# Window attention on 32-row and 32-column pieces of the array, with denominators from the exponentials' accumulators

## The chip, the cores and the metric

One core of one Trainium2 chip. The metric is the device time of one launch in microseconds (us); the lowest and the highest of the runs and their median are given below. Engines are called as the profile calls them: PE (TensorE matmuls), PEld (its weight loads), DVE (VectorE), ACT (ScalarE), POOL (GpSimd), SP (SyncE).

## What is computed

32 sequences of 512 tokens, 64 features, all float32. Token and position embedding; a layer norm; attention in windows of 128 positions, shifted by 64 (8 heads of 8 features, a bias by relative position, -100 across the seam in the last window of each sequence); a residual; a second layer norm; then a mixture of four experts whose gate is a graph-attention layer over 262,144 edges plus one self edge per node. Cut to the part that the change touches:

```python
q, k, v = split_heads(xw @ qkv_weight.T + qkv_bias)
attn = einsum('whqd,whkd->whqk', q * 8 ** -0.5, k) + bias + mask
attn = softmax(attn, axis=-1)
out = einsum('whqk,whkd->wqhd', attn, v).reshape(nw, 128, 64)
out = out @ proj_weight.T + proj_bias
```

## The kernel before

**Stages.** The work is 128 blocks (NB) of 128 tokens, which are also the windows. (1) DVE sorts the edges by destination with the help of PE and ACT transposes, until about 520 us. (2) The attention loop, `attend(n)` on each of DVE, ACT and PE, 128 steps and a few of ramp. (3) From the loop's node rows (`rows_sb`, 24 values per node) POOL gathers one row per edge, 2048 indirect DMAs of 128 rows, while DVE scans them and PE and ACT run the experts. (4) POOL gathers the ends of each node's edges, DVE makes the gates and mixes. POOL scatters part of the node rows during the loop (L322), the last 16 blocks' right behind it, and the gathers of stage 3 follow.

**What orders the loop.** There is no planner: each engine's instructions are written out by hand in the order of its own `attend(n)` (DVE L579, ACT L849, PE L953), and semaphores join them. An engine works its queue in order, so a wait holds all that stands behind it. In step n the scores of block n+1, the probabilities and outputs of block n, the projection of block n-1, and the key and query products of block n+2 are in flight.

**PE in step n, before.** Transpose of the normed block n+2 (L956). Scores of block n+1 (L963): the keys have been multiplied by a mask into `km`, 64 rows by 8 heads x 128 columns, one head's features each and zeros elsewhere, so two matmuls of 512 columns with the whole `qT` as weights give all eight heads. Each float32 matmul is two passes on PE, each with its weight load. Eight transposes of the probabilities (L968) into two banks. Keys and queries in one product (L974), values in another (L975). Transposes, projection and node products (L985, L987, L991), the last with 64 rows. Eight output matmuls (L997), each with weights of 128 columns: head h's eight value columns in their place, zeros elsewhere and ones in columns 64 to 71 for the denominator, all eight summed in `bank_o`; rows 64 to 127 of it hold each head's denominator eight times.

**DVE in step n, before.** Reciprocal of those 64 rows (L582), their product with the outputs (L587), node rows out (L585), the eight minima of bias minus scores, written to `ss` with an accumulator read each (L596), the normed block (L577, L569), the masked keys (L604), the residual (L620), the statistics of one incoming and one outgoing block (L613 to L627), and the reciprocal root of eight blocks' variances, spread in twelve parts over steps (`roots`).

**ACT in step n, before.** Values into `v_wide` (L854), `xT` (L857), the transposed probabilities out of PSUM in two halves (L861), exponentials of block n+1 in two halves of four heads (L846), `qT` between them (L866), `xT2` (L873).

Of the kernel before, what the change touches and what calls it, by code (L numbers as in the profile page):

```python
# [6 lines left out]
def lm_tower_kernel(nc, x, emb, qkv_w, proj_w, bias_rev, gat_t, w_gat, gat_rows, w1, w2, b2_rows, edges, pos_enc, consts, out):  # L7
    f32, bf16, i32 = mybir.dt.float32, mybir.dt.bfloat16, mybir.dt.int32
    ALU, ACT, AX = mybir.AluOpType, mybir.ActivationFunctionType, mybir.AxisListType
    P = 128  # L10
    SEQS, SEQ = x.shape
    D = emb.shape[1]
# [8 lines left out]
    ROW = 24  # L21
# [12 lines left out]
    LN = 8  # L34
    LAST = 2 * LN

    ctx = ExitStack()
    with ctx:
# [27 lines left out]
        sgn_lo, sgn_hi, lane, lane_row = (cst[:, 4 * P + k:4 * P + k + 1] for k in range(4))  # L66
        pe_sb = sb("pe_sb", [P, WIN, D])
        rb_sb = sb("rb_sb", [P, 2, NH, P])
        hmask = sb("hmask", [D, NH])
        qkvw_sb = sb("qkvw_sb", [P, 3 * D])  # L70
# [4 lines left out]
        wg_sb = sb("wg_sb", [D, ROW])  # L75
# [29 lines left out]
        stat = sb("stat", [P, 2, LN, 6])  # L105
        mv = sb("mv", [P, 5, LN, 2])
        rstd = sb("rstd", [P, 5, LN])
        root_t = sb("root_t", [P, EMAX])
        root_y = sb("root_y", [P, EMAX])
        xn = sb("xn", [P, D])  # L110
        xT = sb("xT", [P, P])
        qT = sb("qT", [P, P])
        late = sb("late", [P, 3200])
        v_wide = [late[:, k * 1088:(k + 1) * 1088].rearrange("p (h x) -> p h x", x=P + HD) for k in range(2)]
        v_mat = [late[:, k * 1088:k * 1088 + NH * P].rearrange("p (h x) -> p h x", x=P) for k in range(2)]
        km = late[:, 2176:3200].rearrange("p (h k) -> p h k", h=NH)
# [7 lines left out]
        rden = sb("rden", [D, P])  # L124
        oT = sb("oT", [P, P])
        xT2 = sb("xT2", [D + 1, WIN, P])
# [40 lines left out]
        def pb(name, banks):  # L167
# [7 lines left out]
        bank_q, bank_o = bank0, bank1  # L175
# [7 lines left out]
            emb_gathered xn_ready xT_mm xT_ready kq_mm km_ready q_ready v_ready s_mm nmin_ready probs pT_mm pT_ready o_mm oT_ready  # L183
            proj_mm resid_done xn2_ready xT2_mm xT2_ready gat_mm rows_ready rows_out
# [35 lines left out]
        consts_in = 13  # L220
        LANE_PHASES = range(12, 19)
        L3_STEP, ADDR_STEP = 31, 33
# [3 lines left out]
        def _(sp):  # L226
# [3 lines left out]
            for dst, src in ((cst[:, :], consts[0:P, :]), (pe_sb[:, :, :], pos_enc.rearrange("(w p) d -> p w d", p=P)),  # L230
                             (qkvw_sb[:, :], qkv_w), (projw_sb[:, :], proj_w), (w1_sb[:, :, :], w1.rearrange("e k n -> k e n")),
                             (w2_sb[:, :, :], w2.rearrange("e k n -> k e n")), (wg_sb[:, 0:16], w_gat),
                             (b2_sb[:, :, :].rearrange("p e d -> p (e d)"), b2_rows.to_broadcast([P, NX * D])),
                             (gat_sb[:, :], gat_t),
                             (gr_sb[:, :, :].rearrange("p a b -> p (a b)"), gat_rows.to_broadcast([P, 48])),
# [111 lines left out]
        def _(dve):  # L347
# [9 lines left out]
            for turned in (xT, oT):  # L357
                do(v.memset(turned[D:P, :], 0.0))
                v.memset(turned[D:D + 1, :], 1.0)
# [721 lines left out]
```

## Time and profile before

| | us |
|---|---|
| runs of the kernel, median of 3 | 4153.85 |
| lowest and highest | 4151.34 and 4865.46 |
| the profiled execution | 4154.59 |
| its span, first to last instruction | 4152.7 |
| mean granted TensorE clock over the span | 0.592 of 2.4 GHz |

Times of rows are of the profiled execution, so a sum made from them is set against 4154.59, not against the median. The span is what lies between its first and last instruction; 1.9 us lie around it. The rows are read as: line of the kernel, engine, operation, output <- inputs, partitions x elements, count, then busy us and mean ns of one.

### The profile page before, as it was taken

What the parts mean: (1) busy time and instruction counts of PE and PEld (TensorE: products, weight loads), DVE (VectorE), ACT (ScalarE), POOL (GpSimd) and SP (SyncE); (2) the same over time, 40 slices, a digit from 0 to 9 for tenths busy, and PEclk for the clock granted to TensorE, in tenths of its full rate; (3) what the DMA queues carried; (4) which work ended last, traced back from release to release, by engine and by line L of the source; (5) the groups of instructions that cost most, each with busy time, mean ns of one, the idle gap of its engine ahead of it and who ended that gap; (6) DMA issues with size and microseconds to landing.
All of it is one profiled execution on the core that took longest, in us unless ns stands there. A gap on an engine that the chain in (4) does not pass through costs nothing.

```text
span 4152.7 us, 25989 instructions
## 1 busy us (share of the span) xinstructions
PE 1299.4 (31%) x6585; PEld 962.5 (23%) x6585; DVE 1796.4 (43%) x6223; ACT 849.7 (20%) x2391; POOL 2487.7 (60%) x2567
## 2 busy tenths in 40 slices
PE   0022189999996112211211211121121122112000
PEld 0011167777784001100100110110010011001000
DVE  8999999999994112111211211111121121112157
ACT  0011057677773001000100100000010010001014
POOL 5630064211113777777777777777777777777573
PEclk6555589999997555555555555555555555555555
DMA  2000000000000111111111111111111111111223
GB/s 93 16 13 0 10 13 10 7 4 4 4 4 9 24 24 24 38 24 24 38 24 24 31 31 24 24 38 24 24 38 24 24 24 38 24 24 37 60 73 103
DMA packets 164186, 113.39 MB, mean 27 GB/s; under 512 B 80240, under 2 KB 156837, under 8 KB 163141
## 3 DMA queue, kind: packets, MB, share of 16 engines
q0 software_dynamic: 82016, 33.49, 6.2%
q1 hardware_dynamic: 82021, 78.24, 5.9%
q8 instruction: 54, 0.88, 0.1%
q14 instruction: 95, 0.78, 0.1%
HBM read 58.26 MB, written 53.29 MB: 27 GB/s over the span
## 4 chain that ended last, share of the span: by engine, by line
POOL 49%; DVE 19%; issue 17%; PE 14%; DMA 1%; ACT 0%; SPq 0%; DVEq 0%; POOLq 0%
POOL room L330 47%; DVE room L396 5%; DVE room L397 5%; PE bank L997 5%; PE four L963 4%; PE four L968 2%; POOL late L344 2%; DVE attn_room L596 1%; DVE late L604 1%; DVE rden L582 1%; PE bank L991 1%; PE bank L974 1%; DVE room L467 0%; PE bank L987 0%; PE bank L975 0%
## 5 line engine op out<-in xcount | busy, mean ns | idle before, releaser
L330 POOL DMA_INDIRECT room<-node_rows,src_i x2048 | 1943.6, 949 | 624.0 <-issue 624.0
L682 DVE TENSOR_TENSOR lg<-room 128x256 f32<-128x256 f32 x32 | 13.7, 427 | 2114.1 <-DMA room<-node_rows,src_i 2114.1
L1021 PE MATMUL bank<-xT,w_sb 65*128 65x512 f32 x256 | 230.2, 1081 | 2010.5 <-ACT xT L883 2010.5
L1021 PEld LDWEIGHTS bank<-xT,w_sb 65*128 65x128 f32 x256 | 78.2, 321 | 2126.6 <-ACT xT L883 2025.0
L888 ACT ACTIVATE four<-ex 128x256 f32<-128x256 f32 x32 | 12.4, 387 | 2264.4 <-DVE ex L696 2264.4
L322 POOL DMA_INDIRECT a_tab<-rows_sb,addr_i x128 | 122.8, 959 | 512.1 <-DVE rows_sb L585 395.7
L846 ACT ACTIVATE attn_room<-attn_room,nmin 128x128 f32<-128x128 f32 x1024 | 324.5, 392 | 13.2 <-DVE nmin L596 11.3
L316 POOL DMA_INDIRECT room<-dst_tab,s_i x128 | 121.5, 949 | 294.4 <-DVE s_i L479 252.9
L997 PE MATMUL bank<-prT,late 128*128 128x128 f32 x2048 | 264.4, 283 | 0.0
L963 PE MATMUL four<-late,qT 128*128 128x512 f32 x512 | 247.1, 605 | 2.9 <-DVE late L604 2.6
L997 PEld LDWEIGHTS bank<-prT,late 128*128 128x128 f32 x2048 | 240.7, 193 | 3.9
L1028 PEld LDWEIGHTS four<-w_sb,attn_room 128*128 128x128 f32 x1024 | 220.8, 332 | 89.3 <-ACT attn_room L886 89.3
L1028 PE MATMUL four<-w_sb,attn_room 128*128 128x64 f32 x1024 | 226.0, 422 | 39.8 <-DVE eo L714 38.4
L310 POOL DMA_INDIRECT h_sb<-in_emb,tok_i x128 | 168.2, 1314 | 106.1 <-DMA h_sb<-in_emb,tok_i 55.8
L396 DVE TENSOR_TENSOR room<-room 128x512 f32<-128x512 f32 (+1 forms) x269 | 225.2, 837 | 11.5 <-ACT room L840 0.8
L596 DVE CUSTOM_DVE_ANT_0 attn_room<-rb_sb,four 128x128 f32<-128x128 f32 x1024 | 221.6, 275 | 4.3 <-PE four L963 4.2
L397 DVE TENSOR_TENSOR room<-room 128x512 f32<-128x512 f32 (+1 forms) x269 | 222.9, 829 | 0.0
L861 ACT ACTIVATE prT<-four 128x512 f32<-128x512 f32 x256 | 139.1, 594 | 167.1 <-PE four L968 166.9
L604 DVE TENSOR_TENSOR late<-bank,hmask 64x1024 f32<-64x1024 f32 x128 | 154.7, 1209 | 1.2 <-PE bank L975 1.2
L344 POOL DMA_INDIRECT late<-scan_rows,end_i x128 | 128.5, 1004 | 42.1 <-issue 38.7
L968 PEld LDWEIGHTS four<-cst,attn_room 128*128 128x128 f32 x1024 | 119.9, 141 | 67.4 <-issue 66.7
L706 DVE TENSOR_TENSOR_SCAN room<-ex,room,four 128x64 f32<-128x64 f32 x496 | 132.5, 349 | 4.9 <-DVE bank L700 0.5
(259 smaller groups left out, 2357.4 us busy)
## 6 DMA issues: line engine op xcount, KB each, us to landing
room<-node_rows,src_i POOLq DMA_INDIRECT x2048
scan_rows<-room SPq DMA_DIRECT2D x32, 768.0 KB, 4.8
expert_out<-eo SPq DMA_DIRECT2D x32, 512.0 KB, 3.0
room<-expert_out SPq DMA_DIRECT2D x16, 1024.0 KB, 5.6
a_tab<-xn_all SPq DMA_DIRECT2D x4, 1024.0 KB, 7.4
room<-a_tab SPq DMA_DIRECT2D x32, 128.0 KB, 4.7
room<-in_edges SPq DMA_DIRECT2D x2, 1024.0 KB, 6.1
h_sb<-in_emb,tok_i POOLq DMA_INDIRECT x128, 2.5
```

Source lines behind the costliest of these rows:

```text
L330: gp.indirect_dma_start(nodes[:, c % 2, j, :], None, node_rows, bass.IndirectOffsetOnAxis(ap=src_i[:, c * C + j:c * C + j + 1], axis=0)).t ...
L344: gp.indirect_dma_start(end_rows[:, g % 2, b, :], None, scan_rows, bass.IndirectOffsetOnAxis(ap=end_i[:, at:at + 1], axis=0)).then_inc(end ...
L396: v.tensor_tensor(dst[0], src[0], src[1], ALU.min)
L397: return v.tensor_tensor(dst[1], src[0], src[1], ALU.max)
L596: last = v.tensor_tensor_reduce(out=ss[:, h, :], in0=rb_sb[:, mask, h, :], in1=s_ps[half][:, (h % 4) * P:(h % 4 + 1) * P], scale=1.0, scal ...
L604: v.tensor_tensor(km[0:D, :, :], bank_q[0:D, 0:P].rearrange("p (a k) -> p a k", a=1).to_broadcast([D, NH, P]), hmask[:, :].rearrange("p (h ...
L846: last = a.activation(pr[:, h, :], ss[:, h, :], ACT.Exp, bias=nmin[:, h:h + 1], scale=-1.0)
L963: t.matmul(s_ps[half], qT[:, :], km[:, 4 * half:4 * half + 4, :], start=True, stop=True).then_inc(S["s_mm"], 1)
L968: last = t.transpose(p_ps[half][:, (h % 4) * P:(h % 4 + 1) * P], pr[:, h, :], ident)
L997: last = t.matmul(bank_o[:, 0:P], v_mat[n % 2][:, h, :], prT[:, h, :], start=h == 0, stop=h == NH - 1)
L1021: t.matmul(hid_ps[e % 2][:, :], w1_sb[:, e, :], xT2[:, :, :], start=True, stop=True).then_inc(S["hid_mm"], 1)
L1028: last = t.matmul(p_ps[e // 2][:, col:col + D], hh[:, e, k * P:(k + 1) * P], w2_sb[:, e, :], start=True, stop=True)
```

## The change

Everything is in the attention loop and the layer norms about it:

- Scores. Queries and keys are laid out (by the host, in the weights' columns) so that row group i of 32 partitions holds heads i and i+4, eight rows each. The keys become `kx`, 128 rows by two masked copies. Four matmuls, each on 32 rows with 256 columns, write heads i and i+4 into bank `quarter[i]`.
- Outputs. Head h's values are weights of 32 columns; its output goes to partitions 32 (h mod 4) onwards of `bank_o`, heads 4 to 7 added onto heads 0 to 3. The second half of block n-1's outputs is placed behind the scores of step n.
- Denominators. The exponentials have an accumulator output (`den`); DVE takes the reciprocal of 128x8, lays it out in `rdx` (128x128), PE transposes it, DVE copies it to `rden`.
- Queries, keys and values are three products; both halves of the transposed probabilities go through one bank.
- Node products and `xT2` are done for two blocks in every second step, on 128 rows instead of 64.
- Layer norm by eight blocks at a time (`norms`): mean, centring, square, sum, root in twelve parts and application, one instruction in most slots of a step.
- The address computation is moved by a few steps, the third level is in four parts, and the node rows of the last 16 blocks go out in two halves.

```diff
+        qx = sb("qx", [P, P])
+        kx = sb("kx", [P, 2, P])
+        wg_sb = sb("wg_sb", [P, ROW])
+        xT2 = sb("xT2", [P, WIN, P])
+        score = [quarter[h % 4][:, h // 4 * P:(h // 4 + 1) * P] for h in range(NH)]
...
 (DVE)
             def attend(n):
-                    inverse = do.mark(v.reciprocal(rden[:, :], bank_o[D:P, 0:P]))
-                    v.tensor_tensor(oT[0:D, :], bank_o[0:D, 0:P], rden[:, :], ALU.mult).then_inc(S["oT_ready"], 1)
+                if 0 <= n - 1 < NB:
+                    dve.wait_ge(S["rdT_mm"], n)
+                    v.tensor_copy(rden, bank_y[:, 0:P]).then_inc(S["rdT_kept"], 1)
+                norms(n, 0)
                 if 0 <= n + 1 < NB:
+                    dve.wait_ge(S["s_mm"], n + 2)
+                for half in range(2):
...
+                    if half == 0 and 0 <= n - 1 < NB:
+                        dve.wait_ge(S["o_mm"], n)
+                        dve.wait_ge(S["rdT_kept"], n)
+                        v.tensor_tensor(oT[:, :], bank_o[:, 0:P], rden, ALU.mult).then_inc(S["oT_ready"], 1)
+                    if half == 0:
+                        norms(n, 1)
+                norms(n, 2)
-                    v.tensor_tensor(km[0:D, :, :], bank_q[0:D, 0:P] ... , hmask ... ALU.mult).then_inc(S["km_ready"], 1)
+                    v.tensor_tensor(kx[:, :, :], bank_x[:, 0:P].rearrange("p (a k) -> p a k", a=1).to_broadcast([P, 2, P]),
+                                    wide(head_mask).to_broadcast([P, 2, P]), ALU.mult).then_inc(S["k_ready"], 1)
+                if 0 <= n < NB:
+                    do(v.reciprocal(rd8, den[n % 2]))
+                norms(n, 3)
+                if 0 <= n < NB:
+                    v.tensor_copy(rdx[:, 2 * HD:2 * HD + 1], rd8[:, 0:1])
+                    v.tensor_copy(rdx ... , rd8 ...).then_inc(S["rdx_ready"], 1)
...
 (ACT)
+            def turned(n, half):
+                act.wait_ge(S["pT_mm"], 2 * n + half + 1)
+                a.activation(prT[:, 4 * half:4 * half + 4, :], bank_t[:, :].rearrange("p (h k) -> p h k", h=4), ACT.Copy).then_inc(S["pT_ready"], 1)
+
             def attend(n):
...
+                if 0 <= n < NB:
+                    turned(n, 0)
                 if 0 <= n + 1 < NB:
                     exps(n + 1, 0)
+                if 0 <= n < NB:
+                    if n:
+                        act.wait_ge(S["o_mm"], n)
+                    turned(n, 1)
+                if 0 <= n + 2 < NB:
+                    act.wait_ge(S["k_ready"], n + 3)
+                    if n >= -1:
+                        act.wait_ge(S["s_mm"], n + 2)
+                    a.activation(qx[:, :], bank_x[:, P:2 * P], ACT.Copy).then_inc(S["q_ready"], 1)
+                    a.activation(v_put[(n + 2) % 3], bank_x[:, 2 * P:2 * P + D] ... , ACT.Copy).then_inc(S["v_ready"], 1)
                 if 0 <= n + 1 < NB:
                     exps(n + 1, 1)
+                if n + 3 < NB:
+                    act.wait_ge(S["xT_mm"], n + 4)
+                    a.activation(xT[0:D, :], bank_x[0:D, 320:320 + P], ACT.Copy).then_inc(S["xT_ready"], 1)
...
 (PE)
+            def outputs(n, half):
+                pe.wait_ge(S["pT_ready"], 2 * n + half + 1)
+                for h in range(4 * half, 4 * half + 4):
+                    part = slice(32 * (h % 4), 32 * (h % 4) + 32)
+                    last = t.matmul(bank_o[part, 0:P], v_tile[n % 3][:, h, :], prT[:, h, :], start=half == 0, stop=half == 1)
+                if half:
+                    last.then_inc(S["o_mm"], 1)
+
             def attend(n):
                 if 0 <= n + 1 < NB:
+                    pe.wait_ge(S["k_ready"], n + 2)
                     pe.wait_ge(S["q_ready"], n + 2)
                     if n >= 0:
                         pe.wait_ge(S["nmin_ready"], 2 * n + 2)
+                    for i in range(4):
+                        rows = slice(32 * i, 32 * i + 32)
+                        last = t.matmul(quarter[i][:, 0:2 * P], qx[rows, :], kx[rows, :, :], start=True, stop=True)
+                    last.then_inc(S["s_mm"], 1)
+                if 0 <= n - 1 < NB:
+                    outputs(n - 1, 1)
                 if 0 <= n < NB:
+                    turn(n, 0)
...
+                    for k in range(2):
+                        t.matmul(bank_x[:, k * P:(k + 1) * P], qkvw_sb[:, k * P:(k + 1) * P], xT[:, :], start=True, stop=True)
+                    t.matmul(bank_x[:, 2 * P:2 * P + D], xT[:, :], qkvw_sb[:, 2 * P:2 * P + D], start=True, stop=True).then_inc(S["kqv_mm"], 1)
...
+                    t.matmul(bank_y[:, P:P + D], oT[:, :], projw_sb[:, :], start=True, stop=True).then_inc(S["proj_mm"], 1)
                 if 0 <= n < NB:
                     pe.wait_ge(S["v_ready"], n + 1)
+                    outputs(n, 0)
+                    turn(n, 1)
+                if n + 3 < NB:
+                    pe.wait_ge(S["xn_ready"], ((n + 3) // OCT + 1) * OCT)
+                    if n > -3:
+                        pe.wait_ge(S["v_ready"], n + 3)
+                    t.transpose(bank_x[0:D, 320:320 + P], xn_all[:, n + 3, :], ident).then_inc(S["xT_mm"], 1)
...
+                    pe.wait_ge(S["rdx_ready"], n + 1)
+                    t.transpose(bank_y[:, 0:P], rdx, ident).then_inc(S["rdT_mm"], 1)
```

The helper `norms(n, k)` is called with k = 0 to 4 at five places of DVE's step: ahead of the minima, behind the first four of them, ahead of the masked keys, behind the reciprocal, and at the end. By n mod 8 it holds: positions (0, 1), mean (0, 3), centring (1, 1), square (1, 3) and sum (2, 3) of the octet two ahead; mean (2, 1), centring (3, 1), square (3, 3) and sum (4, 0) of the octet behind; the twelve root parts for both in steps 4 to 7; the two applications at (7, 2) and (7, 4). `turn(n, half)` waits for the exponentials' half and for the last copy out of the bank, and transposes four heads into `bank_t`.

## Rows read from the trace of the kernel before

**Rows 1.** The page's slices, 40 of the span, in tenths; each is 103.8 us.

```profile
PE   0022189999996112211211211121121122112000
...
DVE  8999999999994112111211211111121121112157
...
PEclk6555589999997555555555555555555555555555
```

**Rows 2.** Windows: busy us of PE, PEld, DVE, ACT, POOL; then granted clock, DMA.

```profile
1000.00:1100.00 100.00, 100.00 (x669) 80.20 (x668) 98.14 (x529) 74.68 (x248) 15.32 (x16) 1.00 0.03 4
...
1600.00:2600.00 1000.00, 181.29 (x528) 118.34 (x528) 158.97 (x528) 73.89 (x108) 757.17 (x798) 0.50 0.13 27
```

**Rows 3.** Chain of waits through one step: start us, us, what.

```profile
1208.70 0.11 PE bank L956
1208.81 1.72 PE four L963 x4
1210.53 0.87 PE four L968 x8
1211.40 0.22 PE bank L974 x2
1211.62 0.17 PE bank L975 x2
1211.79 0.11 PE bank L985
1211.90 0.17 PE bank L987 x2
1212.07 0.33 PE bank L991 x2
1212.40 1.98 PE bank L997 x16
```

**Rows 4.** Timeline of the same step: start us, us, engine, line, instructions.

```profile
1210.36 1.04 PE L968 MATMUL four<-cst,attn_room 128*128 128x128 f32 x8
...
1211.00 1.09 ACT L861 ACTIVATE prT<-four 128x512 f32<-128x512 f32 x2 [1.41 <-PE four L968]
...
1211.97 1.27 ACT L846 ACTIVATE attn_room<-attn_room,nmin 128x128 f32<-128x128 f32 x4
...
1213.26 0.27 ACT L866 ACTIVATE qT<-bank 64x128 f32<-64x128 f32 x1
...
1213.44 1.26 ACT L846 ACTIVATE attn_room<-attn_room,nmin 128x128 f32<-128x128 f32 x4
...
1214.91 0.20 ACT L854 ACTIVATE late<-bank 128x64 f32<-128x64 f32 x1
```

**Rows 5.** Groups of the loop, 540 to 1290 us: busy us, mean ns, idle before.

```profile
L596 DVE CUSTOM_DVE_ANT_0 attn_room<-rb_sb,four 128x128 f32<-128x128 f32 x1024 | 221.6, 275 | 4.3 <-PE four L963 4.2
L604 DVE TENSOR_TENSOR late<-bank,hmask 64x1024 f32<-64x1024 f32 x128 | 154.7, 1209 | 1.2 <-PE bank L975 1.2
...
L582 DVE RECIPROCAL rden<-bank 64x128 f32<-64x128 f32 x128 | 122.7, 959 | 10.3 <-PE bank L997 6.4
...
L596 DVE DVE_READ_ACCUMULATOR2_ANT nmin<- 128x1 f32 x1024 | 76.7, 75 | 0.0
...
L530 DVE TENSOR_TENSOR root_t<-rstd 128x8 f32<-128x8 f32 x87 | 11.0, 150 | 0.0
```

**Rows 6.** Groups behind the loop, 1290 to 4153 us, for prices by form.

```profile
L714 DVE TENSOR_TENSOR eo<-four,b_sb 128x256 f32<-128x256 f32 x128 | 45.3, 416 | 7.4 <-DVE room L706 7.2
...
L779 DVE TENSOR_TENSOR attn_room<-attn_room,gr_sb 128x512 f32<-128x512 f32 x1 | 0.7, 692 | 0.0
...
L807 DVE RECIPROCAL g<-g 128x16 f32<-128x16 f32 x1 | 0.3, 253 | 0.0
...
L893 ACT ACTIVATE fix_e<-fix_e 128x8 f32<-128x8 f32 x1 | 0.2, 209 | 10.6 <-DVE fix_e L745 10.6
```

More of the change, by code:

```diff
@@ L356, in _ @@
             v.memset(dummy[:, 20:24], -BIG)
[L357 to L359 removed]
+            do(v.memset(xT[D:P, :], 0.0))
+            v.memset(xT[D:D + 1, :], 1.0)
+            do(v.memset(xT2[D:P, :, :], 0.0))
             v.memset(xT2[D:D + 1, :, :], 1.0)
             do(v.memset(late[:, :], 0.0))
[L362 to L364 removed]
+            for k in range(3):
+                v.memset(v_tile[k][:, 0:1, 2 * HD:2 * HD + 1], 1.0)
+            v.memset(ln_var[:, :], 1.0)
             dve.wait_ge(S["const_loaded"], 16 * consts_in)
@@ L641, in _ @@
+                norms(n, 4)
+            dve.wait_ge(S["a0_zeroed"], 64)
+            do(positions(0, 2 * OCT))
+            for k in range(2):
+                do(ln_mean(k, k))
+                do(ln_center(k, k))
+                do(ln_square(k))
+                do(ln_spread(k))
+            for part in range(12):
+                do(ln_root(part))
+            for k in range(2):
+                ln_apply(k, k).then_inc(S["xn_ready"], OCT)
             for n in range(-2, NB + 1):
                 attend(n)
-                if L3_STEP <= n < L3_STEP + 2:
+                if L3_STEP <= n < L3_STEP + NG:
@@ L858, in attend @@
+                if m >= 0 and m % 2 == 0 and m < NB - LAST:
+                    act.wait_ge(S["xT2_mm"], m + 2)
+                    act.wait_ge(S["rdT_kept"], n)
+                    a.activation(xT2[0:D, m % WIN:m % WIN + 2, :], bank_y[0:D, 192:192 + 2 * P].rearrange("p (w k) -> p w k", k=P), ACT.Copy).then_inc(S["xT2_ready"], 2)
                 if 0 <= n < NB:
-                    for half in range(2):
-                        act.wait_ge(S["pT_mm"], 2 * n + half + 1)
-                        a.activation(prT[:, 4 * half:4 * half + 4, :], p_ps[half].rearrange("p (h k) -> p h k", h=4), ACT.Copy).then_inc(S["pT_ready"], 1)
+                    turned(n, 0)
@@ L876, in _ @@
+            for n in range(-3, NB):
                 attend(n)
@@ L961, in attend @@
                         pe.wait_ge(S["nmin_ready"], 2 * n + 2)
-                    for half in range(2):
-                        t.matmul(s_ps[half], qT[:, :], km[:, 4 * half:4 * half + 4, :], start=True, stop=True).then_inc(S["s_mm"], 1)
-                if 0 <= n < NB:
-                    for half in range(2):
-                        pe.wait_ge(S["probs"], 2 * n + half + 1)
-                        for h in range(4 * half, 4 * half + 4):
-                            last = t.transpose(p_ps[half][:, (h % 4) * P:(h % 4 + 1) * P], pr[:, h, :], ident)
-                        last.then_inc(S["pT_mm"], 1)
@@ new lines, in attend @@
+                m = n - LAST - 1
+                gat = m >= 0 and m % 2 == 0 and m < NB - LAST
+                if 0 <= n - 1 < NB:
+                    pe.wait_ge(S["oT_ready"], n)
+                    if gat:
+                        pe.wait_ge(S["xT2_ready"], m + 2)
+                        for k in range(2):
+                            t.matmul(bank_y[:, 448 + k * ROW:448 + (k + 1) * ROW], xT2[:, m % WIN + k, :], wg_sb[:, :], start=True, stop=True).then_inc(S["gat_mm"], 1)
+                    t.matmul(bank_y[:, P:P + D], oT[:, :], projw_sb[:, :], start=True, stop=True).then_inc(S["proj_mm"], 1)
@@ L1001, in _ @@
+            for n in range(-3, NB + 1):
                 attend(n)
```

345 lines of the change are left out of this document (166 added, 179 removed).

## The prediction

> **What bounds the kernel now.** First the page's slices: TensorE's clock stands at 9 tenths from about 620 to 1250 us, the only stretch in which PE and DVE both stand at 9; before it DVE alone does [rows 1]. The windows put numbers to it: in 1000 to 1100 us PE is busy 100.00, DVE 98.14, ACT 74.68 of 100 us at a granted clock of 1.00 (the 2.4 GHz level); in 1600 to 2600 us POOL has 757 of 1000 us and the clock is 0.50 (1.2 GHz) [rows 2]. The change touches only the attention loop in the first of these, 128 steps of it from 544 to about 1286 us. Gathers on POOL (2048 of them) start when its last rows are out, so what a step gains or loses goes into the end one for one; nothing else of the 2,860 us behind it changes.
>
> The chain of waits through one step then shows PE following itself without a gap: from 1208.70 to 1214.38 us, 5.69 us a step, of which the scores take 1.72, the sixteen output matmuls 1.98, eight transposes 0.87 and the small products the rest [rows 3]. (The chain counts from the modelled ends; starts lie some 0.16 us earlier.) DVE has 2% to spare, so a gain needs both engines relieved.
>
> **The change part by part.** *DVE.* Two costs shrink: the masked key copy of 64x1024, 1.21 us, becomes one of 128x256 (the nearest row, 0.42), and the reciprocal of 64x128 from PSUM, 0.96, becomes one of 128x8 (0.25 at 128x16) [rows 5, 6]. Layer norm goes from some ten small instructions a step to 11 of 512 elements and 12 small ones in eight steps: at 0.69 and 0.15, less the 0.07 by which independent instructions overlap (the minima last 275 ns and start 208 apart), 11 x 0.62 + 12 x 0.08 = 7.8, or 1.0 a step [rows 5, 6]. With eight minima at 0.208 apart (1.67), oT 0.20, key copy 0.34, reciprocal 0.20, rdx 0.30, the copy of the turned reciprocals 0.20, residual and rows 0.25, I get about 4.2 us a step in place of 5.6 (0.98 x 5.69). DVE ceases to be the bound by its sum.
>
> *ACT.* Copies and exponentials stay: 0.747 x 5.69 = 4.25 us a step [rows 2]. New are eight accumulator reads behind the exponentials. No row shows one on ACT. Lower end: nothing; on DVE the read behind each minimum lasts 75 ns [rows 5], but minimum and read together take 208, of which 128 elements are some 138 (256 more cost 276 ns in rows 6), so the read adds next to nothing. Upper end: the 209 ns of the shortest ACT row [rows 6], 8 x 0.209 = 1.7 us. I take 0.075 each (by DVE's row; it is also what a copy of 128 columns occupies beyond its elements: qT to the next instruction is 0.18), 0.6 a step, so 4.85; the ends are 4.25 and 5.9.
>
> *PE.* Fixed pieces, from rows 3: four transposes 0.44; q and k apart, and v, 0.22 + 0.22 + 0.17 = 0.61; projection and node product 0.17 + 0.33 = 0.50 (the latter now two blocks every second step: the same sum). The scores become four matmuls of 32 rows by 256 columns, each in two passes as every f32 product here (L963 x4 for two matmuls). Four passes of 512 took 1.72, so eight of 256 one after another are 1.72 too, and with four pieces side by side two passes, 0.43. An output half is eight passes of 128: one after another 8 x 0.107 = 0.86, side by side 0.21. No row shows such pieces, so these are the ends: S from 0.43 to 1.72, O from 0.21 to 0.86. I take two at a time, S = 0.86, O = 0.43: the two passes of one piece have to follow each other, and in program order only the second of one and the first of the next are neighbours that differ; it is also the pace of the transposes, which each carry a weight load of 128 columns (0.109 apart, eight are 0.87).
>
> Changes of the shape of the array are new: five a step. The nearest row is the 64-row product L991, whose two passes of 24 columns take 0.33 against the 0.17 of the 128-row projection ahead of it [rows 3]: 0.16 for going in and out. I take 0.05 each, 0.25 a step; ends 0 and 1.4 (below).
>
> *The waits.* This decides more than the sums. PE's order ends each step with second transposes (turn(n,1)), then xT(n+3), which waits for v_ready of the same ACT step, and everything of the next step, scores first, stands behind it in PE's queue. ACT writes that v only after it has copied the second transposes out, then q, then v. PE therefore stands still each step. Lengths [rows 4]: from the first of four transposes to ACT's copy, 1210.36 to 1211.00, is 0.64; copy to next instruction 0.49 (two copies, then the exponentials at 1211.97); q 0.18; v 0.20 and 0.05 to hand it over: 0.92. Then xT with its weight load exposed 0.22, on average one transpose of xT2 0.11, the new transpose of the reciprocals 0.11: 0.44.
>
> One round of this loop: 0.44 + 0.61 + 0.50 + 0.64 + 0.92 + 0.44 + 0.25 = 3.80, plus S + 2 O = 1.72, is 5.52 us. Is another engine later? ACT: scores seen at 1.08 (S, 0.17 of pipeline, 0.05), first minima done at 1.99, first copy from 2.03 to 2.52, four exponentials of 0.395 to 4.10; the second transposes are ready for it at 4.11. It just holds. DVE, in the four of eight steps with a 512-element instruction in each half: scores seen to the reciprocals laid out, 0.84 + 0.20 + 0.60 + 0.84 + 0.34 + 0.20 + 0.60 + 0.30 = 3.92, plus 0.25 for their transpose and 1.08, 5.25. Under 5.52.
>
> Ahead of the loop the layer norm of 16 blocks gets eight octet instructions at 0.69 [rows 6], 5.5 us, in place of 32 small ones for the statistics at about 0.15, 4.8; behind it half of the last 16 blocks' rows are handed to POOL ahead of the other half. I count 0 for the two, and 3 us either way as their ends. Loads of constants and memsets lie ahead of the sort, whose start they don't move.
>
> Sum, against the profiled execution's own 4154.6 us (span 4152.7 and 1.9 around it; the median of the runs is 4153.9, so the same): 128 x (5.52 - 5.69) = -22, so 4133 us: no change that a measurement with a bound of 2% (83 us, or 0.65 us a step) can tell.
>
> **The rivals.**
> *All four pieces run together.* S + 2 O = 0.86, the loop 4.66; then DVE (0.43 + 0.22 + 3.92 + 0.25 = 4.82) and ACT (4.85) hold it at about 4.9 to 4.95: -97, 4058 us. For it: distinct rows, columns and banks. Against: the order of the passes. The Trainium skill (TensorE: Matmul & The Clock Gate, Part 3, Measured speedup vs the span model) has 3.07 times for four 32-row pieces and 2.38 for three 32-column ones; as an estimate from that page S = 0.56, O = 0.36, a loop of 5.08 and 4077 us. No run here shows it yet.
>
> *One piece at a time*, which is also the change not doing what it says. S + 2 O = 3.44, loop 7.24: +198, 4353 us. It is slower from S + 2 O above 2.54. For it: every f32 pass in the trace follows the last on PE. Against: nothing in rows.
>
> *Each change of shape empties the array.* Eight transposes are busy 1.04 us [rows 4] for 0.87 of the chain: 0.17 of pipeline, and with it a weight load of 0.11 that can't run ahead, 0.28 each, 1.4 a step in place of 0.25: loop 6.67, +125, 4280 us, slower. Against it is L991's 0.16 for two. The Trainium skill states this as a rule (TensorEngine Tiling (Array Packing), Key Properties: changing the mode drains the engine); the trace has it only for 64 rows, and small.
>
> *ACT becomes the bound.* At 0.209 a read the first four exponentials end at 4.62 and the step is 5.52 + 0.5 = 6.03: +44, 4198 us. Against: nothing but DVE's row.
>
> **How the numbers follow.** Two at a time 0.34 (4090 to 4180 by itself); together 0.24; one at a time 0.12; emptied array 0.12; ACT 0.13; the rest 0.05. The predicted time is 4133 us. The range of 8 in 10 is 4055 to 4250: it takes in the second, the ACT case and half of the emptied array. Faster by over 2% is most of the second and a little of the first, 0.24; slower by over 2% is one at a time and most of the emptied array, 0.22; within 2% 0.54.
>
> **What would show it.** A step of about 5.5 us between s_mm and s_mm; PE idle some 1.2 us a step at the xT transpose, released by ACT's v copy; DVE under 80% in the loop; score matmuls whose eight starts span 0.75 us (0.2: together; 1.5: one at a time); ACT reads of 75 ns. If the chain of waits there runs through exponentials, or the idle time stands before the first output or transpose after a piece, the ACT or the emptied-array case holds, and the forecast is wrong; so it is if the granted clock of the loop is not near 1.00.

## The result and the profile after

The changed kernel takes 4113.0 us (median of 4 runs, 4111.2 to 4115.7) against 4153.9 before: a ratio of 0.9904, 95% interval 0.9885 to 0.9923. It is 41 us faster, by less than 2%. The forecast was 4133 us, within 2%, range 4055 to 4250. The profiled execution took 4111.15 us with a span of 4109.3. The 4865.46 us in the table of the kernel before is one execution in a slower state of the chip; only fast executions are compared here, and 4153.9 is the median of the other three.

The page's slices (40 of the span, 102.7 us each) stand against [rows 1]:

```profile
PE   0021167777773122112112211211121121112000
...
DVE  8999977877761121112112111211111121112157
ACT  0011058888881010001000000100000010001014
...
PEclk6555589999995555555555555555555555555555
```

PE has fallen from 9 tenths to 7 and DVE from 9 to 7 or 8 in the loop, while ACT stands at 8, the fullest of the three. The window of the loop at 1000 to 1100 us (us busy of PE, PEld, DVE, ACT, POOL, then granted clock) stands against [rows 2]:

```profile
1000.00:1100.00 100.00, 78.74 (x826) 56.08 (x825) 75.68 (x487) 87.27 (x395) 19.45 (x19) 0.97 0.03 5
```

PE 78.74, DVE 75.68, ACT 87.27 of 100 us, where they had been 100.00, 98.14 and 74.68. No engine is full any more. The granted clock is 0.97 and not 1.00; that is taken up below.

The chain of waits through a step (start us, us, what) stands against [rows 3]:

```profile
1001.69 0.48 ACT prT L901
1002.17 0.16 ACT qx L921
1002.33 0.12 ACT late L922
...
1002.59 0.27 PE bank L1059
...
1003.11 0.11 PE bank L1071
1003.22 0.64 PE four L1031 x8
1003.87 0.36 PE bank L1019 x8
1004.22 0.59 PE bank L1012 x4
1004.81 0.45 PE bank L1040 x4
```

It is read downward: ACT's second copy of probabilities (L901), q and v (L921, L922), then PE's xT transpose (L1059), the turned reciprocals (L1071), scores (L1031) in 0.64 us, the output half (L1019) in 0.36, four transposes (L1012) in 0.59, the products (L1040). Left out behind them are three more lines of products, the other half (0.36) and again transposes (0.60), after which ACT's copy, q and v follow. That is the round that the prediction wrote down. Before, the chain had been PE alone.

The groups of the loop (busy us, mean ns, idle before and its releaser) show the wait and the new reads:

```profile
L896 ACT ACTIVATE attn_room<-attn_room,nmin 128x128 f32<-128x128 f32 x1024 | 396.3, 396 | 2.8 <-DVE nmin L642 2.8
...
L896 ACT ACTIVATION_READ_ACCUMULATOR attn_room<-attn_room,nmin 128x1 f32 x1024 | 200.7, 196 | 0.0
...
L654 DVE TENSOR_TENSOR kx<-bank,cst 128x256 f32<-128x256 f32 x128 | 53.4, 418 | 5.5 <-PE bank L1041 5.1
...
L1059 PE MATMUL bank<-cst,xn_all 128*64 128x128 f32 x127 | 34.7, 273 | 151.6 <-ACT late L922 151.6
...
L659 DVE RECIPROCAL late<-late 128x8 f32<-128x8 f32 x128 | 24.4, 191 | 0.7 <-ACT attn_room L896 0.7
```

PE stood idle 151.6 us in 127 steps, 1.19 a step, for ACT's v ahead of L1059. The masked key copy takes 418 ns in place of 1209 and the reciprocal 191 in place of 959 [rows 5]. A read of ACT's accumulator is a row of 196 ns. The starts of ACT's instructions (timeline, start us, us, engine, line) say what of that is occupied:

```profile
1000.06 0.39 ACT L896 ACTIVATE attn_room<-attn_room,nmin 128x128 f32<-128x128 f32 x1
...
1000.35 0.19 ACT L896 ACTIVATION_READ_ACCUMULATOR attn_room<-attn_room,nmin 128x1 f32 x1
1000.44 0.39 ACT L896 ACTIVATE attn_room<-attn_room,nmin 128x128 f32<-128x128 f32 x1
```

Exponentials start 0.385 us apart (1000.06, 1000.44 and so on), each with its read 0.29 behind its start. Before, four of them lasted 1.27 [rows 4], so with 392 ns for the last they were 0.293 apart. The read adds 0.092, half of its row.

Where the time went, between the two profiled executions (43.4 us by their spans): the first scores start 2.9 us later than before (546.99 against 544.13), ahead of which the layer norm of the first 16 blocks is now by octets; the last scores of the loop start 38.3 us sooner (1238.44 against 1276.74); from there to POOL's first gather it is 3.0 us shorter (47.4 against 50.4); the rest is 2.1 us shorter. The starts of scores lie 5.444 us apart on average, against 5.769, so the loop gives 127 x 0.325 = 41 us. The 3.0 us can't be put down to the last rows' being out sooner: the versions below share that code, and the same stretch is 46.9 to 51.4 us in them.

### The profile page after: what moved, and what is told of

It reads as the page before. It is cut to its first block, busy times and chain, and to the rows that moved or that the text cites. A ratio compares the mean times of both kernels' runs of the same rounds, so it can differ in the third digit from the quotient of the medians.

```text
span 4109.3 us, 28789 instructions
## 1 busy us (share of the span) xinstructions
PE 1112.5 (27%) x7481; PEld 767.7 (19%) x7481; DVE 1605.2 (39%) x5778; ACT 917.4 (22%) x3359; POOL 2493.3 (61%) x2567
## 4 chain that ended last, share of the span: by engine, by line
POOL 50%; issue 18%; PE 8%; ACT 3%; DVE 3%; DMA 0%; ACTq 0%; DVEq 0%; SPq 0%; POOLq 0%
POOL room L335 47%; PE bank L1012 2%; POOL late L349 2%; PE four L1031 1%; PE bank L1019 1%; ACT attn_room L896 1%; ACT prT L901 1%; PE bank L1040 1%; PE bank L1059 1%; ACT qx L921 0%; PE bank L1049 0%; POOL a_tab L327 0%; PE bank L1050 0%; DVE room L869 0%; ACT room L959 0%
## 5 line engine op out<-in xcount | busy, mean ns | idle before, releaser
L896 ACT ACTIVATE attn_room<-attn_room,nmin 128x128 f32<-128x128 f32 x1024 | 396.3, 396 | 2.8 <-DVE nmin L642 2.8
L642 DVE CUSTOM_DVE_ANT_0 attn_room<-rb_sb,four 128x128 f32<-128x128 f32 x1024 | 232.0, 281 | 46.3 <-PE four L1031 46.3
L896 ACT ACTIVATION_READ_ACCUMULATOR attn_room<-attn_room,nmin 128x1 f32 x1024 | 200.7, 196 | 0.0
L1012 PE MATMUL bank<-cst,attn_room 128*128 128x128 f32 x1024 | 173.7, 294 | 0.0
L901 ACT ACTIVATE prT<-bank 128x512 f32<-128x512 f32 x256 | 151.6, 592 | 86.5 <-PE bank L1012 85.4
L1012 PEld LDWEIGHTS bank<-cst,attn_room 128*128 128x128 f32 x1024 | 111.0, 144 | 53.3 <-issue 39.9
L982 PE MATMUL four<-cst,room 128*128 128x128 f32 x112 | 27.2, 424 | 338.5 <-DVEq L430 186.2
L1019 PE MATMUL bank<-prT,late 128*32 128x128 f32 x2048 | 111.6, 290 | 1.0 <-ACT prT L901 0.9
```

The lines of the kernel that those rows point to most:

```text
L642: last = v.tensor_tensor_reduce(out=ss[:, h, :], in0=rb_sb[:, mask, h, :], in1=score[h], scale=1.0, scalar=3.0e38, op0=ALU.add, op1=ALU.mi ...
L896: last = a.activation(pr[:, h, :], ss[:, h, :], ACT.Exp, bias=nmin[:, h:h + 1], scale=-1.0, accum_out=den[n % 2][:, h:h + 1])
L901: a.activation(prT[:, 4 * half:4 * half + 4, :], bank_t[:, :].rearrange("p (h k) -> p h k", h=4), ACT.Copy).then_inc(S["pT_ready"], 1)
L1012: last = t.transpose(bank_t[:, (h % 4) * P:(h % 4 + 1) * P], pr[:, h, :], ident)
L1019: last = t.matmul(bank_o[part, 0:P], v_tile[n % 3][:, h, :], prT[:, h, :], start=half == 0, stop=half == 1)
```

## The experiments

All are edits of the changed kernel, and "the changed kernel" is its 4113.0 us. Steps are distances from one block's score matmuls to the next block's, read off the timeline; an undisturbed step is one that no stretch of halved clock touches. The kernel before ran beside each group of experiments, with medians of 4152.5, 4152.1 and 4157.4 us, so a difference of medians between groups can be some 5 us off; the ratios in brackets are to the kernel before of the same group.

**Without the reads.** Is ACT, at 87%, the bound?

```diff
+            v.memset(late[:, 816:832], 1.0)
...
-                    last = a.activation(pr[:, h, :], ss[:, h, :], ACT.Exp, bias=nmin[:, h:h + 1], scale=-1.0, accum_out=den[n % 2][:, h:h + 1])
+                    last = a.activation(pr[:, h, :], ss[:, h, :], ACT.Exp, bias=nmin[:, h:h + 1], scale=-1.0)
```

> The changed kernel with the exponentials' accumulator outputs left out (the denominators are a constant 1, so the outputs are not normalized); everything else stays, the reciprocal and its transpose too. Theory A (the step is a round through PE's queue and ACT's copy, q and v; ACT's four exponentials decide only in every other step, where the second copy follows them without a wait, and PE's second transposes are ready 0.29 us sooner): 0.29 us off every second step, 128 x 0.15 = 19 us less than the changed kernel's 4113, 4094 us. Theory B (ACT's occupancy is the bound, it is 87% busy in the loop): exponentials start 0.385 us apart with the read and were 0.293 before it, 8 x 0.092 = 0.74 a step, 94 us less, 4019 us. Theory C (reads are free): 4113 us.

4104.3 us (0.9883 of the kernel before, 0.9866 to 0.9899): 9 us less, where 19 and 94 were expected. Windows, as above:

```profile
900.00:1200.00 300.00, 238.14 (x2481) 169.38 (x2484) 221.86 (x1447) 226.38 (x746) 57.33 (x56) 0.97 0.03 4
```

ACT falls to 226 of 300 us and the time barely moves: its occupancy is not the bound, theory B falls. Theory A got half of its 19 us: steps of 5.26 became 5.12 in two of eight, where 0.29 off every second one was expected, and the others stayed at 5.29 and 5.37. The stretches of halved clock (last section) went from 11 to 13, which gives back about 4 us. Between first and last scores the profiled execution, the slowest of the four, is only 1.1 us shorter.

**Scores on 128 rows.** Do the 32-row pieces run beside each other?

```diff
-   t.matmul(quarter[i][:, 0:2 * P], qx[rows, :], kx[rows, :, :], start=True, stop=True)
+   t.matmul(quarter[i][:, 0:2 * P], qx[:, :], kx[:, :, :], start=True, stop=True)
```

> The changed kernel with each of the four score matmuls on all 128 rows instead of 32 (same count, columns and banks; the sums mix four heads, so the scores are not the reference's). Theory A (the pieces run beside each other and the scores stand on the loop's path): from 0.65 us to 8 passes of 0.215, 1.72 a step, +1.07, and two changes of shape less (-0.1): 128 x 0.97 = 124 us more than 4113, 4237 us; the step about 6.3 us. Rival (PE has slack, ACT is the bound): the 1.3 us that PE stands idle a step take it in, 4113 to 4130 us.

4261.1 us (1.0264, 1.0247 to 1.0281): 148 more, against 124. The undisturbed step is 6.41 to 6.45 where it was 5.26 to 5.37. PE's timeline:

```profile
999.75 0.30 PE L1070 MATMUL bank<-cst,late 128*128 128x128 f32 x1
999.89 1.95 PE L1030 MATMUL four<-kx,qx 128*128 128x256 f32 x8
1001.77 0.43 PE L1019 MATMUL bank<-prT,late 128*32 128x128 f32 x8
```

And the same place in the changed kernel:

```profile
1002.95 0.27 PE L1071 MATMUL bank<-cst,late 128*128 128x128 f32 x1
1003.15 0.71 PE L1031 MATMUL four<-kx,qx 32*128 32x256 f32 x8
1003.80 0.43 PE L1019 MATMUL bank<-prT,late 128*32 128x128 f32 x8
1004.15 0.66 PE L1012 MATMUL bank<-cst,attn_room 128*128 128x128 f32 x4
1004.65 0.61 PE L1040 MATMUL bank<-xT,qkvw_sb 128*128 128x128 f32 x4
```

From the first score pass to the next instruction it is 1.88 us on 128 rows; with pieces, 1003.15 to 1003.80, it is 0.65. Pieces are 2.9 times as fast, and nearly all of it is in the step (+1.15 on average; 0.09 of the 1.23 is saved ahead of the scores, where a change of shape goes): PE's idle 1.2 us hides nothing, because it waits for ACT behind work of its own.

**Outputs on 128 columns.**

```diff
-   t.matmul(bank_o[part, 0:P], v_tile[n % 3][:, h, :], prT[:, h, :], start=half == 0, stop=half == 1)
+   t.matmul(bank_o[:, 0:P], late[:, n % 3 * 272 + half * P:n % 3 * 272 + half * P + P], prT[:, h, :], start=h == 0, stop=h == NH - 1)
```

> The changed kernel with each output matmul's weights 128 columns wide and all eight summed in the whole bank, as the kernel before had them (each probability block then meets four heads' values, so the outputs are not the reference's). Theory A: each half from 0.36 us to 8 x 0.12 = 0.96, +1.2 a step, less some 0.3 for four changes of shape that go: +0.9, in the steps that ACT decides 0.3 of it lies in its slack: 128 x 0.75 = 96 us more than 4113, 4209 us. Rival (PE has slack of 1.3 us): 4113 to 4130 us.

4218.4 us (1.0159, 1.0143 to 1.0176): 105 more, against 96. In PE's timeline:

```profile
1004.58 0.30 PE L1070 MATMUL bank<-cst,late 128*128 128x128 f32 x1
1004.81 0.71 PE L1030 MATMUL four<-kx,qx 32*128 32x256 f32 x8
1005.45 1.16 PE L1018 MATMUL bank<-prT,late 128*128 128x128 f32 x8
1006.45 0.60 PE L1012 MATMUL bank<-cst,attn_room 128*128 128x128 f32 x4
1006.88 0.61 PE L1039 MATMUL bank<-xT,qkvw_sb 128*128 128x128 f32 x4
```

The output half behind the scores is 1.00 us from its first pass to the transposes, the other 0.95 to 0.97, and both were 0.36; the step is 6.25 and 6.39. No stretch of this loop has the clock halved, which takes some 15 us off what the passes add.

**Both.**

```diff
-   t.matmul(bank_o[part, 0:P], v_tile[n % 3][:, h, :], prT[:, h, :], start=half == 0, stop=half == 1)
+   t.matmul(bank_o[:, 0:P], late[:, n % 3 * 272 + half * P:n % 3 * 272 + half * P + P], prT[:, h, :], start=h == 0, stop=h == NH - 1)
...
-   t.matmul(quarter[i][:, 0:2 * P], qx[rows, :], kx[rows, :, :], start=True, stop=True)
+   t.matmul(quarter[i][:, 0:2 * P], qx[:, :], kx[:, :, :], start=True, stop=True)
```

> The changed kernel with scores on 128 rows and outputs on 128 columns together (the two earlier edits; the outputs are not the reference's). If the two add, 4113 + 148 + 105 = 4366 us, the step about 7.3, and with no 32-row or 32-column piece left the granted clock stays at 1.00 in the loop, which takes some 14 us back: 4352. If PE's idle time hides part of either, less: 4300.

4342.9 us (1.0445, 1.0428 to 1.0463); steps of 7.20 and 7.27. The two would add to 148 + 105 = 253 and give 230. The clock explains little of that: the version with 128-column outputs already had no halved stretch in its loop. The undisturbed step is 1.91 longer, and the two alone make 1.11 + 0.98 = 2.10. The 0.19 that are missing lie between the scores and the end of the output half behind them, where the last change of shape is gone too; PE's timeline:

```profile
999.91 1.95 PE L1029 MATMUL four<-kx,qx 128*128 128x256 f32 x8
1001.70 1.05 PE L1018 MATMUL bank<-prT,late 128*128 128x128 f32 x8
```

From the scores to the outputs it is 1.79 where it was 1.88 with scores on 128 rows alone, and that output half takes 0.89 where it took 1.00. Without either kind of piece the change would be 4% slower than the kernel before: the padding of queries and keys to 128 columns, the reciprocals' transpose and the round through ACT are what comes with it; no run separates them.

**Node products on 64 rows.** What does a change of shape cost?

```diff
-   t.matmul(bank_y[...], xT2[:, m % WIN + k, :], wg_sb[:, :], start=True, stop=True)
+   t.matmul(bank_y[...], xT2[0:D, m % WIN + k, :], wg_sb[0:D, :], start=True, stop=True)
```

> The changed kernel with the node products on 64 rows, as the kernel before had them, instead of 128. If a change of the array's shape costs what L991 showed before (0.16 us for in and out), every second step gets 0.16 longer where PE decides: 64 x 0.16 = 10 us more than 4113, 4123 us. If it empties the array and exposes a load (0.28 each), 64 x 0.56 = 36 us more, 4149. If only 32-column pieces cost, 4113.

4133.4 us (0.9958, 0.9944 to 0.9972): 20 more, between the two. Steps with node products are 5.61 in place of 5.37, so in and out together cost 0.24 us (56 steps, 13 us); the rest is the clock, halved in 17 stretches instead of 11. PE's timeline here, then the changed kernel's:

```profile
1018.68 0.34 PE L1041 MATMUL bank<-qkvw_sb,xT 128*128 128x64 f32 x2
1018.94 0.62 PE L1049 MATMUL bank<-wg_sb,xT 64*128 64x24 f32 x4
1019.49 0.43 PE L1050 MATMUL bank<-projw_sb,oT 128*128 128x64 f32 x2
1019.86 0.43 PE L1019 MATMUL bank<-prT,late 128*32 128x128 f32 x8
```

```profile
1005.09 0.33 PE L1041 MATMUL bank<-qkvw_sb,xT 128*128 128x64 f32 x2
1005.26 0.58 PE L1049 MATMUL bank<-wg_sb,xT 128*128 128x24 f32 x4
1005.68 0.41 PE L1050 MATMUL bank<-projw_sb,oT 128*128 128x64 f32 x2
1006.03 0.43 PE L1019 MATMUL bank<-prT,late 128*32 128x128 f32 x8
```

From the value product to the node product it is 0.26 against 0.17, from there to the projection 0.55 against 0.42: the change shows on both sides of the 64-row passes, 0.09 and 0.13, and 0.02 more behind the projection. The same is to be seen around the 32-column pieces. From the start of an output half's last pass to the first transpose the trace has 0.20 us, and 0.11 in the version with 128 columns; the four transposes then take 0.50 from first start to the next product (1004.15 to 1004.65), and 0.43 there (1006.45 to 1006.88). Means over the loop are 0.49 and 0.44, so such a change costs 0.09 ahead and 0.05 behind, 0.15 in all, twice a step.

**Filling PE's idle time.** Why is the granted clock 0.97?

```diff
                     turn(n, 1)
+                    if n + 1 < NB:
+                        pe.wait_ge(S["nmin_ready"], 2 * n + 4)
+                        for k in range(4):
+                            t.matmul(quarter[k][:, 3 * P:4 * P], ones, flip, start=True, stop=True)
```

> The changed kernel with four matmuls of 128x128 by 128 columns (eight passes, 0.86 us) added where PE stands idle for ACT's v; their output is not used. The trace after shows the clock granted at 0.50 for ten short stretches of the loop, each making a step 1.3 us longer, and the version with 128-column outputs shows none. Theory D (how much of the array works decides the grant): the stretches vanish, 10 x 1.35 = 14 us less, 4099 us, though PE does more. Rival (the stretches come by time, or from idle gaps elsewhere): they stay, 4113 us or a little more.

4096.6 us (0.9865, 0.9848 to 0.9881): 16 less with eight more passes on PE a step. Windows of the changed kernel, then of this one:

```profile
700.00:1220.00 520.00, 405.94 (x4243) 289.36 (x4242) 389.34 (x2500) 450.55 (x2029) 104.41 (x104) 0.96 0.03 5
```

```profile
700.00:1220.00 520.00, 491.09 (x5122) 378.00 (x5119) 398.38 (x2564) 459.73 (x2073) 107.76 (x107) 1.00 0.03 5
```

PE works 491 of 520 us instead of 406, and the clock is 1.00 instead of 0.96; of the eleven stretches of halved clock in the loop (ten in this window) one is left. The undisturbed steps are the same, 5.26 and 5.37, so the work added lies wholly in idle time. From first to last scores the loop takes 679.5 us instead of 691.4: 12 of the 16 us are the stretches', and the other 4 lie outside the loop or in the spread between groups.

**The second output half in PE's idle time.**

```diff
-                if 0 <= n - 1 < NB:
-                    outputs(n - 1, 1)
...
                     turn(n, 1)
+                    outputs(n, 1)
```

> The changed kernel with the second output half of a block not behind the next scores but directly behind its own second transposes, where PE stands idle about 1.3 us for ACT's v. Theory A: the copy is there 0.4 us ahead of v and the eight passes take 0.36, so they end about when v arrives; behind the scores 0.36 us and a change of shape go, but one comes ahead of the xT transpose (0.15): step 0.2 to 0.3 shorter where PE decides, nothing where ACT does: 4090 us, 4080 to 4113. Rival (the place behind the scores hides the half): 0.4 a step more, 4160 us.

4092.3 us (0.9856, 0.9840 to 0.9872): 21 less, as theory A had it. Steps are 5.26 and 5.01 to 5.13. The place behind the next scores hides nothing there; the idle time for v does, because the copy that the half needs comes 0.4 us ahead of v. Three of the stretches are left, and the steps that they touch are 7 us over the others of their kind in place of 17.5, so about 10 of the 21 us are the clock's.

**q and v first.** Does the round close over ACT's copy, q and v?

```diff
-                if 0 <= n < NB:
-                    if n:
-                        act.wait_ge(S["o_mm"], n)
-                    turned(n, 1)
                 if 0 <= n + 2 < NB:
...
                     a.activation(v_put[(n + 2) % 3], bank_x[:, 2 * P:2 * P + D].rearrange("p (g i d) -> p g i d", g=2, d=HD), ACT.Copy).then_inc(S["v_ready"], 1)
+                if 0 <= n < NB:
+                    if n:
+                        act.wait_ge(S["o_mm"], n)
+                    turned(n, 1)
```

> The changed kernel with ACT's q and v copies put ahead of its second copy of transposed probabilities instead of behind it. Theory A (the loop closes over copy, q and v): v is out some 0.5 us sooner, PE's wait at the xT transpose shrinks from 1.3 to about 0.8 us or less, until the laid-out reciprocals (DVE) are the last to come: the step goes from 5.32 to about 5.0, 128 x -0.3 = -38, 4075 us. Theory B (ACT's occupancy is the bound): no change, 4113 us, as ACT does the same work. A third way: the second copy, now 0.4 us later, delays the second output half and with it the output product on DVE; then 4100 to 4120.

4061.8 us (0.9783, 0.9767 to 0.9800): 51 less with the same work on every engine, about 10 of it by the clock, as seven stretches are left. The undisturbed step is 4.98 on average instead of 5.31. Theory B falls a second time. Groups that waited, 900 to 1200 us (total us, times, longest):

```profile
PE bank L1059 <- ACT late L918: 20.0, 57, 0.8
```

20.0 us in 57 steps, 0.35 a step in place of 1.18. The steps now fall into two kinds, 4.59 to 4.86 and 5.25 to 5.42. The long ones come in the steps where DVE has 512-element instructions of layer norm between the scores and the laid-out reciprocals: the chain there is DVE's.

**Layer norm later.** Two versions, both with q and v first: `norms(n, 3)` behind the layout of the reciprocals, and behind the residual and the node rows too.

The first:

```diff
                     do(v.reciprocal(rd8, den[n % 2]))
-                norms(n, 3)
                 if 0 <= n < NB:
...
                                   rd8.rearrange("p (g i a) -> p i g a", g=2, a=1).to_broadcast([P, 4, 2, HD])).then_inc(S["rdx_ready"], 1)
+                norms(n, 3)
                 if 0 <= n - 1 < NB:
```

The second:

```diff
                     do(v.reciprocal(rd8, den[n % 2]))
-                norms(n, 3)
                 if 0 <= n < NB:
...
                     v.tensor_copy(rows_sb[:, m:m + 2, :], bank_y[:, 448:448 + 2 * ROW].rearrange("p (w f) -> p w f", f=ROW)).then_inc(S["rows_ready"], 2)
+                norms(n, 3)
                 norms(n, 4)
```

> q and v ahead of the second copy as in e4_qv_first, and the layer norm instruction that stood between the reciprocal and its layout (norms(n, 3), 512 elements in four of eight steps) behind the layout. Theory: in e4's trace the long steps (5.25 to 5.4, four or five of eight) follow DVE from the scores through norm, keys and norm to the layout, the short ones (4.6 to 4.8) ACT; 0.6 us of DVE now lies beside the last transposes and the scores, so long steps fall to ACT's 4.6 to 4.8 or to DVE's own sum: 64 x 0.5 = 32 us less than e4's 4062, 4030 us. Rival (DVE's late instruction delays the next minima by as much as it gained): 4062 us.

> As e7_qv_norm_late, but norms(n, 3) stands behind the residual and the node rows too, as the last of DVE's step. In e7's trace PE waits 0.34 us at the xT2 transposes for the residual, which the late norm instruction had held up: the 0.6 us had only changed its place in the same round. Theory: with it behind both, nothing of PE's waits for it, and it lies beside the last transposes and the scores (1 us): the steps of 5.25 to 5.3 go to 4.8 or 4.9, half of them: 64 x 0.45 = 29 us less than 4060, 4031 us. Rival (it holds up the copy of the turned reciprocals and the next minima by 0.3): 4045 us.

The first gave 4059.8 us (0.9776, 0.9759 to 0.9792), no gain; the rival came out, by another way than it said. Its chain:

```profile
1002.57 0.10 DVE late L664
1002.67 0.59 DVE ln_sum L566
1003.27 0.14 DVE h_sb L669
...
1003.45 0.41 PE bank L1069 x2
```

The layout (L664) was 0.6 us sooner, but the norm instruction (L566) then stood ahead of the residual (L669), and PE's xT2 transposes (L1069) wait for that. The second version gave 4034.1 us (0.9700, 0.9684 to 0.9716), the fastest of all, 26 us under the first, 79 under the changed kernel. Its chain through a step, and its windows:

```profile
951.70 1.64 ACT attn_room L896 x8
...
953.50 0.59 ACT prT L901
954.10 1.53 ACT attn_room L896 x8
```

```profile
900.00:1100.00 200.00, 183.99 (x1906) 125.84 (x1906) 170.80 (x1112) 198.31 (x911) 44.42 (x44) 1.00 0.04 5
```

Here the chain is ACT's alone, and ACT is busy 198 of 200 us; steps are 4.59 to 4.85. The next run shows that in half of the steps another path is no shorter.

**The same without the reads.** On top of the second version above:

```diff
-   last = a.activation(pr[:, h, :], ss[:, h, :], ACT.Exp, bias=nmin[:, h:h + 1], scale=-1.0, accum_out=den[n % 2][:, h:h + 1])
+   last = a.activation(pr[:, h, :], ss[:, h, :], ACT.Exp, bias=nmin[:, h:h + 1], scale=-1.0)
```

> e10_norm_last with the exponentials' accumulator outputs left out (denominators a constant 1, outputs not normalized). Theory: once q and v come first, the short steps of 4.6 are ACT's own sum (8 x 0.385 + two copies + q, v, xT), so the reads now cost up to 0.74 a step until DVE's sum or PE's holds at about 4.3: 3995 us with a chain through DVE. Rival (reads as cheap as in e1_no_reads): at most 10 us less than e10_norm_last.

4010.8 us (0.9648, 0.9632 to 0.9664): 23 less. In three steps of eight 4.59, 4.82 and 4.81 became 4.23, 4.44 and 4.41, in one 4.76 became 4.65, and the other four, of 4.65 to 4.79, did not move:

```profile
900.00:1100.00 200.00, 183.64 (x1980) 130.46 (x1980) 174.73 (x1155) 178.40 (x593) 44.34 (x44) 1.00 0.04 5
```

PE 184, DVE 175, ACT 178 of 200 us. So here the reads do cost, 0.36 to 0.40 us, in the three steps of eight in which nothing else is late.

## Why the prediction was right, and where its terms were off

**The bound, and the round that replaces it.** Right, and shown: no engine is full after the change, PE waits 1.19 us a step (some 1.2 were forecast) at the transpose named, for the copy named. That it is this round, and not ACT's load, was shown from two sides: taking work off ACT gave 9 us, reordering the same work gave 51.

**S and O.** Taken as 0.86 and 0.43, two pieces at a time; they are 0.64 and 0.36 by starts, so the term S + 2 O is 1.36 where 1.72 was used: 0.36 a step, and the term that was most off. The sign given for it did not come: in every undisturbed step the eight score passes start as four within 0.02 us and, 0.29 to 0.32 behind the first of these, four more, so the last starts 0.34 behind the first, where 0.75 was forecast for two at a time, 0.2 for all together and 1.5 for one at a time. More than two overlap, so the reason given for two at a time does not hold; but the scores take more than the 0.43 of two passes, and which passes make up each four the trace does not name. The Trainium skill (TensorE: Matmul & The Clock Gate, Part 3, Measured speedup vs the span model) has 3.07 for four row pieces, here 2.9 by scores with and without them (the estimate from that page was 0.56, measured 0.64). It has 2.38 for three column pieces, and the estimate of 0.36 for an output half is what four of them take here (2.6 times by the halves with and without).

**Changes of shape.** Taken as 0.05 each, 0.25 a step; too small. By starts each costs 0.09 at the switch: ahead of the scores (0.14 from the turned reciprocals with 128-row scores, 0.23 with pieces), between scores and outputs (1.79 against 1.88) and behind an output half; ahead of the first half it shows in the steps with node products. The transposes behind an output half take 0.05 more. That is 0.5 a step, and half of it lies inside the 0.64 and 0.36 above, so that 0.25 is left for the term as the sum had it: the right size by luck. The reading of L991 was faulty: its 0.33 was compared with the projection ahead of it alone, while part of the cost stands in the gap on the other side; the 64-row version measures 0.24 for two, not 0.16 with most of it taken as load. The rival by which each empties the array (0.28) is not what happens either. The Trainium skill's rule (TensorEngine Tiling (Array Packing), Key Properties: a change of tiling mode drains the engine) fits in that each change measured here costs time, but 0.09 to 0.15, a third to a half of what draining and reloading was priced at.

**The step.** An undisturbed step is 5.26 to 5.37, mean 5.31, for the 5.52 of the sum: 0.21 less. By starts, the pieces take off 0.36, and the 0.25 for the changes of shape was counted beside them while it shows in the terms that follow. These were too small by 0.40: from the second transposes to ACT's copy it is 0.84 on average for 0.64, from that copy to the xT transpose 1.01 for 0.92 (v to xT is 0.36 to 0.38, taken as 0.25), and first transposes, products and xT to scores are 0.05, 0.05 and 0.01 over. So the round is right, but part of the nearness of 5.52 is luck: errors both ways. Over 127 steps the undisturbed step gives 127 x (5.684 - 5.312) = 47 us; the halved clock and the long steps near 740 us, which both kernels have and no term had, cost 16.8 us in the changed kernel and 10.7 before, and 41 are left where 22 were forecast.

**ACT's reads.** 0.075 assumed, 0.092 measured. "It just holds" was true of one step in two: with node products ACT waits 0.16 for PE's second transposes; in the other steps its copy follows the exponentials without a wait, 0.18 later than in the steps with node products (0.93 behind the first transpose instead of 0.75).

**DVE.** Forecast under 80%: 75.68. Its path of 5.25 was under the round as computed, and came to the fore at once when q and v went first, at 5.25 to 5.3.

**Ahead of the loop and behind it.** 0 was counted with 3 us either way: +2.9 ahead, and -5.1 behind, of which -3.0 up to the first gather. Versions that share the code behind the loop differ there by as much (46.9 to 51.4 us up to the first gather), so the -5.1 has no cause shown.

**Rivals.** One piece at a time, emptied array and ACT as the bound are refuted by the runs without pieces, with 64 rows and without reads. All four together has the better mechanism, by the starts, but its price was too low: S + 2 O is 1.36, against its 0.86 and the 1.72 of the forecast, and its round of 4.66 lacks the 0.40 above.

## What to carry to other kernels

When an in-order queue waits in the middle of a step for a copy on another engine, write down the round (queue, copy, what stands behind it) and put the copies it closes over first: here that gave 51 us against the change's own 41 (by undisturbed steps 43 against 47), without an instruction less. An engine's busy share said little; 87% busy ACT could shed a seventh of its busy time for 9 us. Its reads cost the full 0.09 each only once the round was broken, and then in three steps of eight. Small matmuls in 32-row and 32-column pieces paid 2.9 and 2.6 times, but count the changes of shape around them at 0.09 to 0.15 us.

## What was not expected of the hardware

The granted clock fell from 1.00 (2.4 GHz) to 0.50 (1.2 GHz) in eleven short stretches of the loop, two in the kernel before. A window inside one, beside one of the same kernel just before:

```profile
1005.00:1008.00 3.00, 2.04 (x23) 1.53 (x21) 2.97 (x17) 2.84 (x13) 0.00 (x0) 1.00 0.00 0
1009.00:1012.00 3.00, 3.00 (x24) 1.96 (x20) 2.54 (x19) 1.25 (x7) 2.22 (x3) 0.50 0.18 26
```

Ten of the eleven made one step about 1.4 us longer (6.66 among 5.3); the other lies near 740 us, where steps are long in the kernel before too. From 790 us on they begin 54.6 us apart, one after the other; in the version with 64-row node products mostly 34.1 apart, with scores on 128 rows often 27.3. PE had not been idle for more than 1.6 us at a time in the loop, 1.3 from 560 us on. With the idle time filled there was one such stretch; with outputs on 128 columns none, though PE was busy there for 427 of 520 us and not much more than 406; with scores on 128 rows thirteen, with PE busy 425 of 520; with neither kind of piece one, right at the start; with q and v first seven, with PE busy 264 of 300 us; in the fastest version two. So neither the kind of pieces nor PE's busy share orders them by itself. That work put into the idle time removes them, and that they cost 12 us of the loop here, is shown; what exactly decides the grant stays open.

An accumulator read on ACT shows as 196 ns and occupies 92. On DVE a read shows as 75 to 82 ns and adds next to nothing: minima with reads start 0.21 us apart, and behind the output product (L648), as large and without a read, the next instruction starts 0.21 later too (1004.77 and 1004.98). Row lengths alone would have made the first twice as dear as it is.
